# Row picking by one-hot products: tables of 49 columns on 128 partitions, the last column's parts in three lanes of one product

## The edit

The tables get 128 partitions of 49 nodes (128 x 49 = 6272) in place of 125 of 50. The kernel's own node arrays keep 125 partitions of 50, so the table is written to memory in that layout (22 rows of zeros behind it) and read back in the other; the three parts are made from what was read. Before, the parts were made from SBUF at once. Of the 7 groups the last has then one node, in lane 0. Its second and third part are copied to lanes 1 and 2 of the first part's table, and one product takes all three: 6 x 3 + 1 = 19 products a set. So that the mask keeps them, the lane codes get three versions, equal for all but the last node; partitions 16 to 31 read the second and 32 to 47 the third. The one-hots are compared on 128 partitions. The order of the five splitting operations and the first one-hots is swapped, and the splits wait for the table's load.

```diff
-NG = (J + LANES - 1) // LANES
+TP1, TJ = 128, 49
+NG = (TJ + LANES - 1) // LANES
+SOLO = (NG - 1) * LANES * F
...
             sp.wait_ge(S("h_conv1"), 1)
             sp.dma_start(nodes(d_h), flat(h)).then_inc(S("tab_conv1"), 16)
+            def pick_table(L, table):
+                sp.dma_start(HT[L], table.rearrange("(p j) f -> p (j f)", p=TP1)).then_inc(S("n_ht"), 16)
+
+            sp.wait_ge(S("tab_conv1"), 32)
+            pick_table("conv1", d_h)
...
-            for a, to in enumerate((d_pick, d_lane, d_type)):
+            sp.wait_ge(S("code_solo"), 1)
+            for a, to in ((0, d_pick), (1, d_lane[0]), (2, d_type), (4, d_lane[1]), (5, d_lane[2])):
...
-                    sp.dma_start(LI[L][s], d_lane[bass.ds(at, n)].partition_broadcast(128))\
+                    sp.dma_start(LI[L][s][0:3 * F], d_lane[:, bass.ds(at, n)].unsqueeze(1).broadcast_to([3, F, n]))\
+                        .then_inc(S(f"n_code{s}"), 16)
+                    sp.dma_start(LI[L][s][3 * F:128], d_lane[0, bass.ds(at, n)].partition_broadcast(128 - 3 * F))\
                         .then_inc(S(f"n_code{s}"), 16)
...
+            sp.wait_ge(S("tab_conv2"), 16 * (NT + 1))
+            pick_table("conv2", d_tab["conv2"])
             narrow("conv2")
...
+                if j == J - NODES:
+                    sp.wait_ge(S("xn"), NCH)
+                    sp.dma_start(nodes(d_feat), flat(h)).then_inc(S("tab_feat"), 16)
+                if j == J - 1:
+                    sp.wait_ge(S("tab_feat"), 16 * (NT + 2))
+                    pick_table("rel", d_feat)
...
             for c, (lo, hi) in enumerate(TAIL):
+                sp.wait_ge(S("h_nn"), c + 1)
+                sp.dma_start(nodes(d_feat)[:, lo * F:hi * F], flat(h[:, lo:hi, :])).then_inc(S("tab_feat"), 16)
                 sp.wait_ge(S("nn_rows"), c + 1)
...
+            sp.wait_ge(S("tab_feat"), 16 * (2 * NT + 2))
+            pick_table("nn", d_feat)
             narrow("nn")
...
-                for g in range(NG):
+                for g in range(NG - 1):
                     for part in range(PARTS):
-                        ins = pe.matmul(PS[:, acc_at(L, q):acc_at(L, q) + w],
-                                        TB[:, part, g * LANES * F:(g + 1) * LANES * F], OH[L][i][:, g, at:at + w],
-                                        start=g == 0 and part == 0, stop=g == NG - 1 and part == PARTS - 1)
-                ins.then_inc(S("n_acc"), 1)
+                        pe.matmul(PS[:, acc_at(L, q):acc_at(L, q) + w],
+                                  TB[:, part, g * LANES * F:(g + 1) * LANES * F], OH[L][i][:, g, at:at + w],
+                                  start=g == 0 and part == 0, stop=False)
+                pe.matmul(PS[:, acc_at(L, q):acc_at(L, q) + w], TB[:, 0, SOLO:SOLO + LANES * F],
+                          OH[L][i][:, NG - 1, at:at + w], start=False, stop=True).then_inc(S("n_acc"), 1)
...
+            dve.wait_ge(S("code_t"), 8)
+            link(v.tensor_scalar(codeT[:, 3, :], codeT[:, 0, :], 128.0 * (NG - 1), None, ALU.is_ge))
+            link(v.tensor_tensor(codeT[:, 4, :], codeT[:, 1, :], codeT[:, 3, :], ALU.add))
+            v.tensor_tensor(codeT[:, 5, :], codeT[:, 4, :], codeT[:, 3, :], ALU.add).then_inc(S("code_solo"), 1)
...
-                        ins = v.tensor_scalar(OH[L][i][:, c, 0:n], PI[L][s][0:P, at:at + n], lane[0:P, c:c + 1], None, ALU.is_equal)
+                        ins = v.tensor_scalar(OH[L][i][:, c, 0:n], PI[L][s][:, at:at + n], lane[:, c:c + 1], None, ALU.is_equal)
...
-                h0 = h[:, :, :].rearrange("p j f -> p (j f)")
-                t1 = tmp[:, :, :].rearrange("p j f -> p (j f)")
-                t2 = tmp2[:, :, :].rearrange("p j f -> p (j f)")
-                link(v.tensor_copy(TB[:, 0, 0:J * F], h0))
-                link(v.tensor_tensor(t1, h0, TB[:, 0, 0:J * F], ALU.subtract))
-                link(v.tensor_copy(TB[:, 1, 0:J * F], t1))
-                link(v.tensor_tensor(t2, t1, TB[:, 1, 0:J * F], ALU.subtract))
-                v.tensor_copy(TB[:, 2, 0:J * F], t2).then_inc(S("n_tb"), 1)
                 one_hot(0, 0, 0, 0, 0, NG)
+                ht, rest, rows = HT[L], HR[L], slice(0, TJ * F)
+                dve.wait_ge(S("n_ht"), 16 * (NARROW.index(L) + 1))
+                link(v.tensor_copy(TB[:, 0, rows], ht))
+                link(v.tensor_tensor(rest, ht, TB[:, 0, rows], ALU.subtract))
+                link(v.tensor_copy(TB[:, 1, rows], rest))
+                link(v.tensor_tensor(ht, rest, TB[:, 1, rows], ALU.subtract))
+                link(v.tensor_copy(TB[:, 2, rows], ht))
+                v.tensor_copy(TB[:, 0, SOLO + F:SOLO + 2 * F], TB[:, 1, SOLO:SOLO + F])
+                v.tensor_copy(TB[:, 0, SOLO + 2 * F:SOLO + 3 * F], TB[:, 2, SOLO:SOLO + F]).then_inc(S("n_tb"), 1)
```

More of the change, by code:

```diff
@@ L132, in total @@
             nq = NQ[L]
-            codes = 48 if L == "rel" else 32
+            codes = 64 if L == "rel" else 48
             return {"g0": 16 * pooled(L) * (HALF + 1), "g1": 16 * pooled(L) * HALF,
@@ L183, in graph_layers @@
         irel = sb("irel", [P, C], i32)
-        TB = sb("TB", [P, PARTS, NG * LANES * F], bf16)
+        TB = sb("TB", [TP1, PARTS, NG * LANES * F], bf16)
         lane = sb("lane", [128, NG + 1])
@@ L203, in one_hots @@
         def one_hots(L, ats):
-            return [ar(at, NG * ((chunk_cols(L, i) + 1) // 2)).bitcast(bf16).rearrange("p (g c) -> p g c", g=NG)
+            return [arena[:, at:at + NG * ((chunk_cols(L, i) + 1) // 2)].bitcast(bf16).rearrange("p (g c) -> p g c", g=NG)
                     for i, at in enumerate(ats)]
@@ L237, in graph_layers @@
               "rel": codes("rel", (27100, 28600)), "nn": codes("nn", (32904, 34592))}
+        HT = {L: arena[:, at:at + TJ * F] for L, at in (("conv1", 1600), ("conv2", 1600), ("rel", 3440), ("nn", 8624))}
+        HR = {L: arena[:, at:at + TJ * F] for L, at in (("conv1", 2400), ("conv2", 2400), ("rel", 4240), ("nn", 9424))}
         MK = {"conv1": masks(1600), "conv2": masks(1600), "rel": masks(3440), "nn": masks(6624)}
@@ L287, in graph_layers @@
         tval = work.bitcast(f32)
-        codeT = arena[0:C // CQ, o:o + 2 * CQ * P].bitcast(fp16).rearrange("q (a c) -> q a c", a=4); o += 2 * CQ * P
+        codeT = arena[0:C // CQ, o:o + 3 * CQ * P].bitcast(fp16).rearrange("q (a c) -> q a c", a=6); o += 3 * CQ * P
         assert o <= AR, o
@@ L301, in graph_layers @@
         PS = ctx.enter_context(nc.psum_tensor("PS", [128, 4096], f32))
-        d_h = dram("d_h", [N, F])
+        d_h = dram("d_h", [TP1 * TJ, F])
         d_sub = dram("d_sub", [P, SUB], i32)
@@ L310, in graph_layers @@
         d_pick = dram("d_pick", [C * P], fp16)
-        d_lane = dram("d_lane", [C * P], fp16)
+        d_lane = dram("d_lane", [3, C * P], fp16)
         d_type = dram("d_type", [C * P], fp16)
@@ L318, in graph_layers @@
         d_run = {k: dram(f"d_run_{k}", [E, WIDTH[k]]) for k in NARROW}
-        d_tab = {"conv1": d_h, "conv2": dram("d_h2", [N, F]), "rel": d_rel, "nn": d_nn}
-        d_feat = dram("d_feat", [N, F])
+        d_tab = {"conv1": d_h, "conv2": dram("d_h2", [TP1 * TJ, F]), "rel": d_rel, "nn": d_nn}
+        d_feat = dram("d_feat", [TP1 * TJ, F])
         index = {"conv1": srci, "conv2": srci, "rel": irel, "nn": srci}
         def nodes(t):
-            return t.rearrange("(p j) f -> p (j f)", p=P)
+            return t[0:N].rearrange("(p j) f -> p (j f)", p=P)
         def edges(t):
@@ L381, in _ @@
             sp.dma_start(flat(x), nodes(A["x"])).then_inc(S("l_x"), 16)
+            for table, sem in ((d_h, "tab_conv1"), (d_tab["conv2"], "tab_conv2"), (d_feat, "tab_feat")):
+                sp.dma_start(table[N:TP1 * TJ, :], headb[0:TP1 * TJ - N, 0:F]).then_inc(S(sem), 16)
             sp.dma_start(srci[:, :], edges(A["src"])).then_inc(S("l_st"), 16)
@@ L413, in _ @@
             sp.dma_start(nodes(d_h), flat(h)).then_inc(S("tab_conv1"), 16)
+            def pick_table(L, table):
+                sp.dma_start(HT[L], table.rearrange("(p j) f -> p (j f)", p=TP1)).then_inc(S("n_ht"), 16)
+            sp.wait_ge(S("tab_conv1"), 32)
+            pick_table("conv1", d_h)
             sp.wait_ge(S("d_kr"), 32)
             sp.wait_ge(S("code_t"), 12)
-            for a, to in enumerate((d_pick, d_lane, d_type)):
+            sp.wait_ge(S("code_solo"), 1)
+            for a, to in ((0, d_pick), (1, d_lane[0]), (2, d_type), (4, d_lane[1]), (5, d_lane[2])):
                 sp.dma_start(to.rearrange("(q c) -> q c", c=CQ * P), codeT[:, a, :]).then_inc(S("d_code"), 16)
-            sp.wait_ge(S("d_code"), 48)
+            sp.wait_ge(S("d_code"), 80)
             for k in range(D8):
@@ L482, in _ @@
                 sp.wait_ge(S("h_soft"), c + 1)
-                sp.dma_start(nodes(d_feat)[:, lo * F:hi * F], flat(h[:, lo:hi, :])).then_inc(S("tab_soft"), 16)
+                sp.dma_start(nodes(d_feat)[:, lo * F:hi * F], flat(h[:, lo:hi, :])).then_inc(S("tab_feat"), 16)
             sp.wait_ge(S("x6_0"), 16 * (5 * HALF + 3))
@@ L606, in narrow @@
```

(22 more changed lines are left out.)

## The computation

```python
h = relu(layernorm(x)); x = x + gcn_conv twice (norm = dinv[src] * dinv[dst])
h = relu(layernorm(x)); x = x + edge softmax layer   # e1, e2 = (efeat @ W) * h[src], max, exp, sum by dst
h = relu(layernorm(x)); x = x + segment_sum(einsum('ei,eio->eo', h[src], W_rel[rel_type]) * e, dst)
h = relu(layernorm(x)); x = x + segment_sum(einsum('eoi,ei->eo', (edge_attr @ edge_w + edge_b), h[src]), dst)
```

## Where the time went without the edit

| | |
|---|---|
| median time | 9752.3 us |
| profiled execution, time / span | 9742.4 us / 9740.6 us |
| PE busy | 8099.5 us (83%) |
| POOL busy | 6838.5 us (70%) |
| DVE busy | 7316.8 us (75%) |
| ACT busy | 3030.7 us (31%) |
| mean granted TensorE clock | 0.927 |
| conv1 and conv2, gathers from the first to the last | 259.3 to 2890.3 us |
| softmax layer, gathers | 3020.8 to 6359.4 us |
| rel, gathers | 6702.8 to 8171.2 us |
| nn, gathers | 8318.2 to 9633.2 us |

### One profiled run, no edit

How to read it: one execution, slowest core, us unless ns; L and a number is a source line. 1 busy time by engine, 2 the same in 40 slices (tenths; PEclk the granted TensorE clock), 3 DMA queues, 4 the chain that set the end, 5 groups by cost and what they waited for, 6 DMA issues and landing times.

```text
span 9740.6 us, 132710 instructions
## 1 busy us (share of the span) xinstructions
PE 8099.5 (83%) x37269; PEld 4287.6 (44%) x37269; DVE 7316.8 (75%) x12995; ACT 3030.7 (31%) x12664; POOL 6838.5 (70%) x5177
## 2 busy tenths in 40 slices
PE   0899996999994888888888888846999995899994
PEld 0466663555551333333333333323655553555552
DVE  1566663444545999999999999987878785788884
ACT  0111111000004777777777777742000000000000
POOL 5688885777767766666666666636888887688887
PEclk6899996999996999999999999977999997999997
DMA  1333432222223777777777777766322221333332
GB/s 32 99 102 102 109 100 54 59 68 69 61 54 89 205 202 202 203 205 205 204 203 202 203 205 206 204 184 181 79 73 78 73 75 43 104 102 99 100 106 47
DMA packets 821262, 1215.28 MB, mean 125 GB/s; under 512 B 236715, under 2 KB 686344, under 8 KB 800376
## 3 DMA queue, kind: packets, MB, share of 16 engines
q1 hardware_dynamic: 573062, 996.22, 32.9%
q0 software_dynamic: 212624, 110.62, 9.8%
q10 hardware_dynamic: 35440, 106.85, 3.3%
HBM read 419.84 MB, written 787.23 MB: 124 GB/s over the span
## 4 chain that ended last, share of the span: by engine, by line
PE 41%; POOL 27%; ACT 17%; issue 9%; DVE 4%; DMA 2%; SPq 1%; DVEq 0%; ACTq 0%; POOLq 0%
POOL arena L567 27%; PE PS L958 21%; ACT arena L781 14%; PE PS L1124 5%; PE PS L1125 4%; PE PS L980 4%; PE PS L1093 2%; PE PS L1094 1%; ACT arena L822 1%; PE PS L941 1%; DVE arena L1878 1%; PE PS L1085 1%; PE PS L1077 1%; PE PS L1087 1%; ACT arena L800 1%
## 5 line engine op out<-in xcount | busy, mean ns | idle before, releaser
L958 PE MATMUL PS<-arena,TB 125*128 125x500 bf16 (+1 forms) x18711 | 4066.0, 373 | 106.2 <-DVE arena L1402 93.2
L567 POOL DMA_INDIRECT arena<-d_feat,srci x1650 | 2116.1, 1282 | 1249.2 <-ACT arena L781 765.8
L958 PEld LDWEIGHTS PS<-arena,TB 125*128 125x128 bf16 x18711 | 1832.2, 99 | 2009.4 <-issue 170.0
L567 POOL DMA_INDIRECT arena<-d_h,srci x1485 | 1932.8, 1302 | 610.3 <-issue 442.0
L781 ACT ACTIVATE arena<-PS,arena 125x32 f32<-125x32 f32 x10560 | 2011.9, 445 | 354.9 <-PE PS L1077 228.0
L1402 DVE TENSOR_SCALAR arena<-arena,lane 125x2000 bf16<-125x2000 f16 (+2 forms) x1848 | 1224.1, 721 | 364.9 <-PE PS L958 241.3
L1414 DVE SCALAR_TENSOR_TENSOR arena<-arena,lane,PS 128x500 f32<-128x500 f16 x891 | 637.2, 715 | 1101.4 <-PE PS L958 947.8
L567 POOL DMA_INDIRECT arena<-d_rel,irel x858 | 1208.4, 1408 | 306.2 <-issue 261.2
L567 POOL DMA_INDIRECT arena<-d_nn,srci x759 | 1069.5, 1409 | 283.3 <-issue 230.4
L1124 PE MATMUL PS<-arena,ident 125*125 125x512 f32 x1650 | 961.1, 665 | 314.1 <-DVE arena L1706 211.6
L1125 PE MATMUL PS<-arena 125*125 125x512 f32 x1650 | 885.7, 620 | 0.0
(11 more groups left out here) (278 smaller groups left out, 7227.6 us busy)
## 6 DMA issues: line engine op xcount, KB each, us to landing
d_smax<-arena SPq DMA_DIRECT2D x165, 1120.0 KB
d_sums_low<-arena SPq DMA_DIRECT2D x330, 560.0 KB
d_sums_high<-arena SPq DMA_DIRECT2D x330, 560.0 KB
arena<-d_pick SPq DMA_DIRECT2D x66, 843.8 KB
arena<-d_lane SPq DMA_DIRECT2D x66, 843.8 KB
d_x<-arena ACTq DMA_DIRECT2D x165, 241.7 KB
arena<-d_x SPq DMA_DIRECT2D x165, 241.7 KB
d_rel<-arena SPq DMA_DIRECT2D x50, 669.4 KB
```

What stands on the lines that cost most here:

```text
L567: gp.indirect_dma_start(out=dst, out_offset=None, in_=table, in_offset=bass.IndirectOffsetOnAxis(ap=index, axis=0)).then_inc(S(sem), 16)
L958: ins = pe.matmul(PS[:, acc_at(L, q):acc_at(L, q) + w], TB[:, part, g * LANES * F:(g + 1) * LANES * F], OH[L][i][:, g, at:at + w], start=g ...
```

## Timing with the edit

Run time stayed within half a per cent, down by 0.28%.

| | before | after |
|---|---|---|
| median time | 9749.5 us (8 runs) | 9719.72 us (8 runs, 9716.81 to 9726.84) |
| ratio | | 0.9972, 95% interval 0.9961 to 0.9983 |
| profiled span | 9740.6 us | 9717.7 us |
| PE busy | 8099.5 us (83%) | 7811.0 us (80%) |
| POOL busy | 6838.5 us (70%) | 6877.6 us (71%) |

What follows compares the result with a forecast made beforehand. The prediction took TensorE to bound conv2 and GpSimd's gathers to bound conv1, rel and nn. Its terms, 65 + 10 + 2 + 8 - 5 = 80 us saved, gave 9672 us, range 9625 to 9735 us.

Steps and rivals of the forecast that it cites:

- What bounds the layers: Four picked layers: TensorE limits conv2; conv1 has TensorE full but gathers back to back; rel and nn are bound by GpSimd.
- What the products are worth: Two of 21 products saved per set: 65 us in conv2, 10 in conv1, 2 in rel, 8 in nn.
- In three layers it delays TensorE, which then has room: Layer starts: table's trip through memory and splits behind the first one-hots delay TensorE, which has room; 5 us in all.
- The size of the delay: Before the splits in each layer: the table goes to memory and back, estimated at 3 to 5 us a layer.
- The other side: GpSimd-bound layers: VectorE's denser work stretches gathers by 0.05 us each, 119 us, ending at 9790 us; slower 0.08.

## Afterwards

### Why the prediction was wrong

The four layers that pick rows by one-hot products are conv1, conv2, rel and nn. In each block of 50 edge columns GpSimd gathers the first 22 to 26, TensorE picks the others by products with one-hots that VectorE compares from loaded codes, and VectorE scans the rows of both.

**Main cause of the measured outcome.** The two saved products are worth 84 us: with 19 products a set, the second and third part of the last group of nodes left out, and nothing else changed, the kernel took 9657.9 us against 9741.4. What the change adds takes 57 us of that back (ratios 0.9972 with all of it and 0.9913 with the products alone, a difference of 0.0059, with half-widths of 0.0011 and 0.0017; the profiled spans differ by 59.2 us). Most of it is paid at the starts of three of these layers. The first products of conv2 and nn begin 16 us later than before (25.8 and 25.9 us after the layer's first gather, where it was 10.1 and 9.6), those of conv1 22 us later. Against the kernel with the saved products alone the first scans of conv1, conv2 and nn begin 22.4, 13.3 and 16.2 us later. GpSimd has by then gathered its two blocks and stands until the scans are done, 24.5, 16.2 and 16.3 us longer than there, and since its gathers set the pace of the rest of the layer, the delay stays. All its waits for scans are 93.2 us in the changed kernel and 36.2 us with the products alone. In conv1 and conv2 the layers are longer by as much, 25.7 and 16.3 us; nn is only 2.9 us longer, as its gathers were 17 ns shorter in the trace of the changed kernel, which is 13 us for 759 and has no known cause. The rest of the spans' difference is 5.5 us ahead of rel and 6.5 us in rel, from gathers 8 ns longer.

**What bounds the layers: right in three of four.** The forecast took TensorE for the limit in conv2 and the gathers for that in the others. conv2 was bound by TensorE, and rel and nn by GpSimd's gathers, which follow each other with only 0.30 us of issue. conv1 stood at both limits: its gathers followed each other as closely, but from 500 to 1500 us the chain of waits was all TensorE's, which fell behind a little in every block: the gather of the block heads could start only 34.1 us after the last gather of rows. After the change all four layers are bound by the gathers: they hold 45% of the chain of waits in place of 27%, the products 2% in place of 21%.

**What the products are worth: right in sum, mixed in its terms.** The forecast said 65 us in conv2, 10 in conv1, 2 in rel and 8 in nn, together 85; with the products alone it was 57.8, 27.1, 6.3 and -9.0, together 82. That the two sums lie so close is luck, as the misses of the terms cancel. conv2 gave less because its gathers, no longer held up, took 1.286 instead of 1.254 us on average, which is 23 us for 726 of them. conv1 gave more, as TensorE no longer fell behind: those 34.1 us fell to 12.3 us, and GpSimd's first wait for scans from 27.7 to 19.2 us. In nn the gathers grew from 1.409 to 1.426 us.

**The step that failed: "In three layers it delays TensorE, which then has room; I count 5 us in all."** It is the size and the reasoning of the term for what the change adds. Room on TensorE does not help in conv1, conv2 and nn, since the delay reaches GpSimd through the scans of block 0 before TensorE can catch up, and GpSimd has no room. Beside 19 products the additions cost 57 us. With the additions and all 21 products the kernel was 67 us slower than before (9808.5 against 9741.4); there TensorE is full in conv1 and conv2, and its own late start counts. The forecast counted 5. The trace of before had the sign: GpSimd already stood 27.7 us in conv1 and 16.0 us in nn for the scans at the start of the layer and never again in it. What comes ahead of the first scan adds to such a wait about one for one.

In rel the sentence came true, though not for its reason: the first product was 12.2 us later (25.1 us after the first gather in place of 12.9) and the layer took 1496.2 us in place of 1496.0. GpSimd never waits for scans there, because its gathers wait for a copy by ScalarE and so may run one block further ahead of the scans. That this buffer is what absorbs the delay is read from the code and the traces; no run took it away.

**The size of the delay was missed too.** 3 to 5 us a layer were allowed for the way of the table to memory and back. With the splitting operations put first, VectorE waited 5.5 us for the table in conv2, but the codes of the first block, not the table, arrive last. They arrive late for two reasons. Their lane part is now one transfer whose slowest dimension is 3, and the loads of the first two blocks end in conv2 with ten microseconds at 60 to 79 GB/s, most of them of the second block's; made as three broadcasts of 16 partitions, the first one-hots of conv2 began 5.3 us sooner. And they are issued behind the wait for the stored table and the table's load; with both undone they began 7.0 us after the first gather instead of 16.2, and with the order alone 14.7. The splits were hidden in the wait for the codes before and stand behind the one-hots now; put back ahead of them, GpSimd's waits for scans fell by 14.5 us and the kernel took 9704.5 us. With the shape and the order both mended it took 9703.2 us.

**The stage ahead of rel.** The forecast had nothing there. The copy of `h` and the reading of the table share the queue with the last stores of the relation table, and GpSimd's wait for those grew from 45.0 to 51.8 us, which is the 6.7 us by which this stage is longer. That this is the cause was read in the traces and not isolated.

**The other side.** The forecast's strongest way to a slower kernel was longer gathers in the layers bound by GpSimd. There they did not lengthen: 1.350 after 1.347 us in conv1, 1.409 after 1.408 in rel, 1.409 in nn both times. They did in conv2, from 1.254 to 1.287 us, but that is inside what the products alone gained. The time lies in the stated range; the gain is 30 us where 80 were forecast.

**What stays open.** Of the 16 us of delay in conv2, some 4 are the splits and 9 the codes' shape and order; the last few, among them the table's own way, were not isolated. Nor was the part that the five code stores, in place of three, have in the later start of conv1. The times of the runs with the load's shape, the order, both, or the splits changed differ from the changed kernel's by less than their intervals; for them the verdict rests on the waits and starts in the traces. Why the gathers' mean changes from run to run was not tested.

### What to carry to other kernels

When two engines run at nearly the same pace, look at the first item of the pipeline too: if the engine that will set the pace already stands still at the start of a stage, every microsecond put ahead of the first item is paid nearly in full, however much room the other engines have. Then count the buffers between the two: in rel one more of them went with a delay of 12 us that cost nothing. Price a change's setup at the place where the pace-setting engine waits, and add what was hidden behind a wait before and is not any more. In a broadcast load keep the outermost dimension large: split one of shape 3 x 16 x n into three of 16 rows.

### What the runs showed of the hardware

- A load of 328 KB from memory to 48 partitions, of shape 3 x 16 x n, runs at 60 to 79 GB/s once nothing but the gathers runs beside it, where the DMA engines moved 170 to 432 GB/s ahead of it. The same bytes as three loads of 16 partitions leave no such tail.
- GpSimd's gathers of 125 rows take 1.205 us at least, and their mean depends on what else runs: in conv2 1.254 and 1.251 us in the two kernels with 21 products, 1.283 to 1.287 us in the six with 19, all with the same 726 gathers. The Trainium skill, "GPSIMD Engine Reference", section "Key points", states that GpSimd shares its SBUF interfaces with VectorE and contends with some of its operations. No run here isolates that; the traces only show that the mean is larger where GpSimd stands still less (in conv2 21.4 us for scans in the changed kernel, 102.2 us with 21 products and the additions; in conv1 1.350 us with 43.7 us of such waits and 1.285 us with 102.7). In nn the mean moves between 1.409 and 1.426 us without following the waits.
- With TensorE no longer full, its granted clock in the windows fell a little: from 0.99 to 0.96 in nn and from 0.96 to 0.92 in rel, and over the whole kernel from 0.927 to 0.911 (1.0 is 2.4 GHz, 0.5 is 1.2 GHz, and these are means over both levels). The gathers set the pace there; no run isolates what the lower clock costs.
